# Router inputs of four chunks computed inside the last twelve attention steps, and the router loop in turns

## The chip, the core and the metric

The kernel runs on one core of a Trainium2 chip. The metric is device microseconds of the whole execution; the number compared is the median of several runs. The profiled execution is one of these runs, with a record of every instruction.

## The reference

One transformer block on 4 sequences of 1024 tokens with 128 features. The tokens are counted through as 4096 rows, 32 tiles of 128 or 8 chunks of 512.

```python
x = layernorm(x + attention(x))          # 16 heads of 8, softmax(q k / sqrt(8) - slope_h |i - j|) v, then W_out
aff = x @ centroids.T                    # 64 experts
_, idx = top_k(aff + expert_biases, 8)
w = sigmoid(aff[idx]); w = w / (sum(w) + 1e-8)
cw[token, idx] = w
h = silu(x @ W_up[e])                    # every expert for every token
out = layernorm(x + silu(x @ Ws_up) @ Ws_down + sum_e cw[:, e] * (h @ W_down[e]))
```

## The kernel before

**Stages.** Attention runs in 16 groups (a sequence and four heads each) of 16 steps, NSTEP = 256. Then comes the router, which gives the matrix cw (token by expert), and then the experts: 264 units of 512 tokens by a pair of experts, the shared expert's four units first in each half of the tokens. All queues are written out by hand: each engine has its own instruction stream, and the engines meet at semaphores (`wait_ge`, `then_inc`).

**An attention step s.** TensorE issues four score matmuls (`scores(s, i)`, into three banks in turn), with `p_t_v(s - 2)`, probabilities times V, between the third and the fourth. ScalarE takes each score bank with an exponential (L1031). GpSimd multiplies the diagonal blocks of the probabilities (L1446); `p_t_v` waits for that and for the four exponentials of its step. Through most of the steps TensorE and VectorE also work two steps and more ahead on the maximum pass: score tiles in the two halves of `ring_a`, reduced on VectorE (L1166). This pass ends twelve steps before attention does, and `ring_a` is free from there on. Every eighth step ScalarE copies the finished sums (`take_u`, L1004), the sync engine turns them through memory, VectorE inverts the denominators (`invert_sums`, L1192), and `den_back` brings them back. When a chunk's sums are complete, GpSimd multiplies (`normalise_att`, L1399), TensorE applies W_out (`project_out`, L776), and VectorE adds the result to x1 (`add_rows`, L1197).

**The first layer norm.** Per chunk: statistics (L1201, L1206) on VectorE, variance plus eps (L1215), a power of -1/2 on GpSimd (`inverse_root`, L1405), one Newton step of four operations on VectorE (L1217 to L1220), and the normalisation tile by tile (L1226). Chunks 0 to 5 (EARLY = 6) have their moments in the last twelve steps and one `inverse_std` of 24 columns; their tiles are normalised on VectorE in the last three steps. Chunks 6 and 7 end with attention; ScalarE normalises two of their four tiles each (`norm`, L1047).

**The router.** A chunk passes through: four transposes on TensorE (L843), a rounded copy x_hi on ScalarE (L1057), the remainder x_lo on VectorE (L1291), the affinities as three matmuls x_hi·cent_hi, x_hi·cent_lo, x_lo·cent_hi (L859), a copy with the bias added on ScalarE (aff_t, L1063), four transposes back (L872), a sigmoid on ScalarE (L1070), `route` on VectorE (the top eight, the mask, the sum and its reciprocal, L1269 to L1282), the product cw on GpSimd (L1473), transposes (L883) and a copy to cw_t on ScalarE (L1081), and from there to memory. Each engine has a loop over `c`, in which chunk c is turned, the affinities of c - 1, the routing of c - 2 and the cw of c - 4 are done. x_hi and x_lo are also the experts' inputs. The experts' loop begins on TensorE with `up` (L902), after all routings; the weights per token come back as `cb`, first used by the fifth unit.

Memory: the tiles of attention (`stack`, `probs` and others) and those of the router and the experts lie in the same place. `stack` has three buffers of 20 KB a partition; the last group of heads uses the first.

## Time and profile before

| | |
|---|---|
| median of 3 runs | 1166.37 us (1163.34 to 1168.54) |
| the profiled execution | 1163.36 us |
| its span (first to last instruction) | 1161.5 us |
| mean granted TensorE clock | 0.965 of full speed |
| busy: TensorE, VectorE, ScalarE, GpSimd | 92%, 89%, 80%, 27% of the span |

The profiled execution has 1.9 us around its span. Times in the rows below count from the start of the span. Busy shares are averages over stages with different limits, and the stage that the change touches is a small part of the span.

### The profile page before, as it was taken

To read this page: it belongs to the slowest core of one execution; us is meant where nothing else is said; L and a number is where in the kernel's file an instruction comes from. 1 tells how busy PE (TensorE), PEld (TensorE's weight loads), DVE (VectorE), ACT (ScalarE), POOL (GpSimd) and SP (SyncE) were. 2 spreads that over 40 slices of the span, in tenths; PEclk is the share of its full clock that TensorE was granted. 3 is DMA by queue.
4 is the path that set the end of the run, shared out by engine and by line. 5 is a ranking of instruction groups with operands and counts; after the bars stand their busy time and mean duration, and the time that the engine had idled before them with its cause. 6 is when DMAs were issued, how large, how long until landed. Compare 5 with 4: busy or idle time off the path is not lost. (4 is left out here: it accounts for less than half of the span.)

```text
span 1161.5 us, 22923 instructions
## 1 busy us (share of the span) xinstructions
PE 1072.3 (92%) x7560; PEld 565.3 (49%) x7560; DVE 1036.7 (89%) x2010; ACT 934.4 (80%) x1780; POOL 307.9 (27%) x452
## 2 busy tenths in 40 slices
PE   6569999999999999999999987599999998999993
PEld 3223333333333333333333324478888875777772
DVE  3579999999999999999999965979999998999996
ACT  6438888888888888888888886588888877888883
POOL 3513344644344443443443334100000000000001
PEclk9769999999999999999999998899999999999997
DMA  5862445343434334443432001256566644666661
GB/s 170 226 164 71 134 129 149 108 125 99 120 113 113 110 102 104 116 114 115 114 98 86 26 23 52 98 204 234 227 232 249 238 151 175 233 227 238 241 218 37
DMA packets 89122, 167.99 MB, mean 145 GB/s; under 512 B 21028, under 2 KB 52772, under 8 KB 80292
## 3 DMA queue, kind: packets, MB, share of 16 engines
q1 hardware_dynamic: 88072, 165.72, 45.3%
q8 instruction: 61, 1.00, 0.4%
q10 hardware_dynamic: 932, 0.80, 0.2%
q14 instruction: 57, 0.47, 0.1%
HBM read 138.95 MB, written 26.74 MB: 143 GB/s over the span
## 5 line engine op out<-in xcount | busy, mean ns | idle before, releaser
L1166 DVE CUSTOM_DVE_ANT_0 junk<-ring_a,corr_add_sb 128x1024 bf16<-128x1024 f32 x512 | 601.9, 1218 | 39.4 <-PE ring_a L722 28.4
L1031 ACT ACTIVATE probs<-banks 128x512 f32<-128x512 f32 x1024 | 536.9, 603 | 94.7 <-PE banks L752 83.7
L752 PE MATMUL banks<-stack 60*128 60x128 bf16 (+3 forms) x1792 | 315.1, 289 | 11.5 <-DMA stack<-max_rows 6.3
L1446 POOL TENSOR_TENSOR probs<-probs,corr_mul_sb 128x256 f32<-128x256 f32 x256 | 187.3, 732 | 386.1 <-ACT probs L1031 385.6
L768 PE MATMUL banks<-probs,v_stage 128*32 128x512 f32 x2048 | 273.4, 606 | 2.5
L752 PEld LDWEIGHTS banks<-stack 60*128 60x128 bf16 x1792 | 128.5, 94 | 289.3 <-ACT probs L1031 256.1
L709 PE MATMUL ring_a<-stack 58*128 58x512 bf16 x512 | 200.0, 392 | 13.8 <-DVE row_max L1166 12.3
L902 PE MATMUL banks<-x_hi,w_two 128*128 128x512 f32 x528 | 210.2, 399 | 0.0
L722 PE MATMUL ring_a<-stack 58*128 58x128 bf16 (+2 forms) x1280 | 202.0, 255 | 0.0
L1324 DVE TENSOR_TENSOR hid_w<-cb,hid 128x512 f32<-128x512 f32 x256 | 177.3, 693 | 26.1 <-ACT hid L1089 1.2
L1089 ACT ACTIVATE hid<-banks 128x512 f32<-128x512 f32 x264 | 158.4, 600 | 48.4 <-PE banks L902 45.9
L1331 DVE TENSOR_TENSOR hid_lo<-hid_w,hid_hi 128x512 fp32r<-128x512 f32 x264 | 180.8, 685 | 0.3
L923 PE MATMUL ring_a<-hid_hi,w_two 128*128 128x512 f32 x528 | 167.6, 399 | 7.8 <-DVE hid_lo L1331 7.6
L1095 ACT CAST hid_hi<-hid_w 128x512 fp32r<-128x512 f32 x264 | 162.1, 614 | 9.5 <-DVE hid_w L1324 9.5
L1405 POOL TENSOR_TENSOR rstd<-var_eps,minus_half 128x4 f32<-128x4 f32 (+3 forms) x6 | 12.4, 2063 | 399.8 <-DVE var_eps L1215 399.8
L902 PEld LDWEIGHTS banks<-x_hi,w_two 128*128 128x128 f32 x528 | 100.2, 190 | 23.9
L923 PEld LDWEIGHTS ring_a<-hid_hi,w_two 128*128 128x128 f32 x528 | 90.3, 189 | 43.5 <-DVE hid_lo L1331 27.0
L902 PE MATMUL banks<-x_lo,w_two 128*128 128x512 f32 x264 | 104.9, 397 | 0.0
L923 PE MATMUL ring_a<-hid_lo,w_two 128*128 128x512 f32 x264 | 104.1, 394 | 0.0
L722 PEld LDWEIGHTS ring_a<-stack 58*128 58x128 bf16 x1280 | 86.0, 95 | 9.5 <-issue 0.3
L709 PEld LDWEIGHTS ring_a<-stack 58*128 58x128 bf16 x512 | 47.7, 93 | 70.5 <-DVE row_max L1166 59.7
L768 PEld LDWEIGHTS banks<-probs,v_stage 128*32 128x32 f32 x2048 | 40.4, 108 | 56.0 <-issue 38.3
(96 smaller groups left out, 639.3 us busy)
## 6 DMA issues: line engine op xcount, KB each, us to landing
cb<-cw_dram SPq DMA_DIRECT2D x64, 1024.0 KB, 5.0
part_raw<-w_dram SPq DMA_DIRECT2D x66, 256.0 KB, 5.1
stack<-k_dram SPq DMA_DIRECT2D x94, 96.0 KB
stack<-k_dram SPq DMA_DIRECT2D x31, 288.0 KB
w_dram<-part_raw SPq DMA_DIRECT2D x33, 256.0 KB, 3.6
u_dram<-part_raw SPq DMA_DIRECT2D x32, 256.0 KB, 3.1
stack<-q_dram SPq DMA_DIRECT2D x30, 192.0 KB
stack<-q_dram SPq DMA_DIRECT2D x90, 64.0 KB
```

Of the source, the lines that this page charges most:

```text
L709: nc.tensor.matmul(ring_a[:, entry % 2, 512 * g:512 * g + 512], stack[64 * g:64 * g + ROWS_A, n % 3, at:at + 128], stack[64 * g:64 * g + R ...
L722: last = nc.tensor.matmul(ring_a[:, entry % 2, 512 * u + 128 * lo:512 * u + 128 * lo + width], stack[64 * u:64 * u + ROWS_A, n % 3, at:at ...
L752: last = nc.tensor.matmul(banks[:, entry % 3, 128 * lo:128 * lo + width], stack[64 * kh:64 * kh + ROWS_B, n % 3, kc:kc + 128], stack[64 * ...
L768: last = nc.tensor.matmul(bank_u[32 * h:32 * h + 32, :], v_stage[:, n % 2, key_tile(s, h), h, :], probs[:, s % NP_SLOTS, h, :], start=t == ...
L902: last = nc.tensor.matmul(banks[:, v % 4, :], w, x[:, tok:tok + 512], start=m == 0, stop=m == 2)
L923: last = nc.tensor.matmul(acc[:, q, :], w, h[:, v % 4, :], start=p < 0 and m == 0, stop=p == E // 2 - 1 and m == 2)
L1031: nc.scalar.activation(probs[:, s % NP_SLOTS, i, :], banks[:, b_entry["st", s, i] % 3, :], ACT.Exp).then_inc(st_free, 1)
L1095: nc.scalar.copy(hid_hi[:, v % 4, :], hid_w[:, v % 2, :]).then_inc(hi_done, 1)
L1166: nc.vector.tensor_tensor_reduce(out=junk[:, entry % 2, :], in0=ring_a[:, entry % 2, :], in1=corr_add[:, h, 896 - 128 * qt:896 - 128 * qt ...
L1324: nc.vector.tensor_tensor(hid_w[:, v % 2, :], cb[:, n % 3, 512 * q:512 * q + 512], hid[:, v % 2, :], ALU.mult).then_inc(hw_done, 1)
L1331: nc.vector.tensor_tensor(hid_lo[:, v % 4, :], hid_w[:, v % 2, :], hid_hi[:, v % 4, :].bitcast(f32), ALU.subtract).then_inc(lo_done, 1)
L1446: nc.gpsimd.tensor_tensor(blk, blk, mul, ALU.mult).then_inc(diag_done, 1)
```

## The change

Four chunks (AHEAD = 4) are turned, rounded and multiplied with the centroids inside the last twelve attention steps (244 to 255; LAST = 244). Moments are taken two chunks to a step, in steps 244 to 246, with two variances, and two roots and Newton steps (16 and 8 columns). VectorE normalises the tiles of chunks 0 to 5 in steps 247 to 251. TensorE transposes chunk c behind the last score matmul of step 249 + c, into the halves of `ring_a` that the maximum pass has left, and computes its affinities behind step 251 + c. ScalarE copies x_hi of chunk c behind the second exponential of step 250 + c, and the first two aff_t behind the last exponential of steps 252 and 253. VectorE takes the remainders in steps 250 to 253. GpSimd does the roots in steps 246 and 247 and the split of the centroids in step 248. To leave `stack`'s first buffer alone, hid_hi, hid_lo and hid (20 KB together) are placed ahead of x_hi.

The router's loops run over `k`, in turns: turn k routes chunk k, turns chunk k + 4 and computes the affinities of chunk k + 3. The projections of chunks 6 and 7 stand in turns 0 and 1; VectorE has a block for each (`late_chunk`), with the Newton step and the normalisation one turn later. Two more roots follow from this, so later ones have numbers one higher.

In the diff below the order is that of the file: tiles, TensorE, ScalarE, VectorE, GpSimd.

```diff
+        hid_hi = sb("hid_hi", [128, 4, 512], f32r)
+        hid_lo = sb("hid_lo", [128, 4, 512], f32r)
+        hid = sb("hid", [128, 2, 512])
         x_hi = sb("x_hi", [128, T], f32r)
         x_lo = sb("x_lo", [128, T], f32r)
-        cw_t = sb("cw_t", [64, N_CHUNK, 512])
-        cb = sb("cb", [128, 3, 2048])
         cent_hi = sb("cent_hi", [128, 2 * E], f32r)
         cent_lo = sb("cent_lo", [128, 2 * E], f32r)
         aff_t = sb("aff_t", [128, 2, 512])
+        cw_t = sb("cw_t", [64, N_CHUNK, 512])
+        cb = sb("cb", [128, 3, 2048])
...
         def pr_of_step(s):
-            return [c for c in range(N_CHUNK - 1) if pr_step(c) == s]
+            return [c for c in range(EARLY) if pr_step(c) == s]
+        EARLY, AHEAD = 6, 4
+        LAST = NSTEP - 12
...
+            def turn_x(c, psum):
+                pe.wait_ge(normed_d, c + 1)
+                if c >= EARLY:
+                    pe.wait_ge(normed_a, c - EARLY + 1)
+                if c == 0:
+                    pe.wait_ge(a_free, A_ENTRIES)
+                if c >= 2:
+                    pe.wait_ge(xt_lo, c - 1)
+                if AHEAD <= c < AHEAD + 2:
+                    pe.wait_ge(st_free, B_ENTRIES)
+                for t in range(4):
+                    last = nc.tensor.transpose(psum[:, 128 * t:128 * t + 128], x1[:, 4 * c + t, :], ident32[:, :])
+                last.then_inc(xt_full, 1)
+            def affinities(n):
+                if n == 0:
+                    pe.wait_ge(cent_split, 2)
+                pe.wait_ge(xt_lo, n + 1)
+                if n >= 2:
+                    pe.wait_ge(aff_sb, n - 1)
...
+                    last = nc.tensor.matmul(ring_a[:, n % 2, 512:1024], w[:, :], x[:, tok], start=m == 0, stop=m == 2)
+                last.then_inc(afft_full, 1)
...
                 for c in pr_of_step(s):
                     project_chunk(c)
+                if LAST + 5 <= s < LAST + 9:
+                    turn_x(s - LAST - 5, ring_a[:, (s + 1) % 2, 0:512])
+                if LAST + 7 <= s < LAST + 11:
+                    affinities(s - LAST - 7)
...
-            for c in range(N_CHUNK + 4):
...
+            for k in range(N_CHUNK + 2):
+                if k < N_CHUNK:
+                    pe.wait_ge(aff_sb, k + 1)
+                    if k == 0:
                         pe.wait_ge(st_free, B_ENTRIES)
+                    if k == 1:
+                        pe.wait_ge(u_taken, NJ)
+                    if k >= 2:
+                        pe.wait_ge(aff_taken, k - 1)
                     for t in range(4):
+                        last = nc.tensor.transpose(ring_u[:, k % 2, 128 * t:128 * t + 128],
+                                                   aff_t[:, k % 2, 128 * t:128 * t + 128], ident32[:, :])
                     last.then_inc(aff_full, 1)
+                if k + AHEAD < N_CHUNK:
+                    turn_x(k + AHEAD, ring_b[:, k % 2, :])
+                if k and k + AHEAD - 1 < N_CHUNK:
+                    affinities(k + AHEAD - 1)
+                if k < 2:
+                    pe.wait_ge(xt_lo, AHEAD)
+                    project_out(EARLY + k, ring_a[:, k, 0:512], [pr_full])
+                n = k - 2
                 if n >= 0:
                     pe.wait_ge(cw_done, n + 1)
...
+                    if i == 1 and LAST + 6 <= s < LAST + 10:
+                        take_x(s - LAST - 6, ring_a[:, s % 2, 0:512])
+                    if i == HG - 1 and LAST + 8 <= s < LAST + 10:
+                        take_affinities(s - LAST - 8)
...
+            for k in range(N_CHUNK + 2):
+                if k < N_CHUNK:
+                    act.wait_ge(aff_full, k + 1)
...
                                          ACT.Sigmoid).then_inc(sig_done, 1)
+                if k + AHEAD < N_CHUNK:
+                    take_x(k + AHEAD, ring_b[:, k % 2, :])
+                if k + 2 < N_CHUNK:
+                    take_affinities(k + 2)
+                if 1 <= k < 3:
+                    act.wait_ge(rstd_done, k + 2)
+                    norm(EARLY + k - 1)
+                if k == N_CHUNK - 1:
                     nc.scalar.activation(warm[:, :], ident32[:, 0:1], ACT.Silu)
                     round_parts(0)
                     round_parts(1)
-                n = c - 4
+                n = k - 2
                 if n >= 0:
                     act.wait_ge(cwt_full, n + 1)
                     nc.scalar.copy(cw_t[:, n, :], ring_a[0:E, n % 2, 0:512]).then_inc(cwt_sb, 1)
...
-                elif NSTEP - 12 <= s < NSTEP - 6:
-                    moments(s - (NSTEP - 12))
-                elif s == NSTEP - 6:
-                    dve.wait_ge(dve_chain, steps[0])
-                    inverse_std(0, slice(0, 4 * EARLY))
-                elif s >= NSTEP - 3:
-                    for c in range(2 * (s - NSTEP + 3), 2 * (s - NSTEP + 3) + 2):
-                        normalise_tiles(range(4 * c, 4 * c + 4))
+                elif s < LAST + 3:
+                    for c in range(2 * (s - LAST), 2 * (s - LAST) + 2):
+                        moments(c)
+                    if s > LAST:
+                        dve.wait_ge(dve_chain, steps[0])
+                        variance(slice(0, 16) if s == LAST + 1 else slice(16, 24))
+                elif s == LAST + 3:
+                    newton_step(0, slice(0, 16))
+                    normalise_tiles(range(0, 4))
+                elif s == LAST + 4:
+                    normalise_tiles(range(4, 8))
+                    newton_step(1, slice(16, 24))
+                elif s == LAST + 5:
+                    normalise_tiles(range(8, 12))
+                    normalise_tiles(range(12, 16))
+                elif s < LAST + 8:
+                    c = s - LAST - 2
+                    normalise_tiles(range(4 * c, 4 * c + 4))
+                    remainder_of_x(s - LAST - 6, ring_a[:, s % 2, 0:512])
+                elif s < LAST + 10:
+                    remainder_of_x(s - LAST - 6, ring_a[:, s % 2, 0:512])
                 if s % 8 == 4 and s >= 12:
                     invert_sums((s - 12) // 8)
...
+            def late_chunk(c):
+                dve.wait_ge(pr_full, c - EARLY + 1)
+                add_rows(c, ring_a[:, c % 2, 0:512]).then_inc(pr_taken, 1)
+                dve.wait_ge(pr_taken, c - EARLY + 1)
+                link(statistics(c))
+                link(aggregate(c))
+                variance(slice(4 * c, 4 * c + 4))
+            for k in range(N_CHUNK):
+                route(k)
+                if k == 0:
                     invert_sums(NJ - 1)
+                if k + AHEAD < N_CHUNK:
+                    remainder_of_x(k + AHEAD, ring_b[:, k % 2, :])
+                if k == 0:
+                    late_chunk(EARLY)
+                elif k == 1:
+                    newton_step(2, slice(4 * EARLY, 4 * EARLY + 4))
+                    normalise_tiles(range(4 * EARLY + 2, 4 * EARLY + 4))
+                    late_chunk(EARLY + 1)
+                elif k == 2:
+                    newton_step(3, slice(4 * EARLY + 4, 4 * EARLY + 8))
+                    normalise_tiles(range(4 * EARLY + 6, 4 * EARLY + 8))
...
+            def split_centroids():
+                pool.wait_ge(a_free, A_ENTRIES)
+                nc.gpsimd.tensor_copy(cent_hi[:, :], cent[:, :]).then_inc(cent_split, 1)
+                pool.wait_ge(cent_split, 1)
+                nc.gpsimd.tensor_tensor(cent_lo[:, :], cent[:, :], cent_hi[:, :].bitcast(f32), ALU.subtract
+                                        ).then_inc(cent_split, 1)
...
-                if s == NSTEP - 5:
-                    inverse_root(0, slice(0, 4 * EARLY))
+                if s == LAST + 2:
+                    inverse_root(0, slice(0, 16))
+                elif s == LAST + 3:
+                    inverse_root(1, slice(16, 24))
+                elif s == LAST + 4:
+                    split_centroids()
             normalise_att(N_CHUNK - 2)
...
+            inverse_root(2, slice(4 * EARLY, 4 * EARLY + 4))
             normalise_att(N_CHUNK - 1)
             for c in range(N_CHUNK):
+                if c == 1:
+                    inverse_root(3, slice(NT - 4, NT))
                 pool.wait_ge(sel_done, c + 1)
```

## Rows read from the trace of the kernel before

**Rows 1.** busy us of each engine in two stretches, clock, DMA

```profile
680.00:700.00 20.00, 16.60 (x126) 5.12 (x130) 8.49 (x54) 17.69 (x37) 7.23 (x10) 1.00 0.08 24
...
720.00:740.00 20.00, 12.55 (x62) 10.47 (x62) 14.47 (x78) 10.14 (x19) 4.14 (x5) 0.76 0.12 34
```

**Rows 2.** ScalarE timeline: start, length, operation, count, idle before it

```profile
706.03 2.07 ACT L1031 ACTIVATE probs<-banks 128x512 f32<-128x512 f32 x4 [0.33 <-PE banks L752]
...
708.43 0.60 ACT L1031 ACTIVATE probs<-banks 128x512 f32<-128x512 f32 x1 [0.33 <-PE banks L752]
...
710.31 0.59 ACT L1004 COPY part_raw<-banks 128x512 f32<-128x512 f32 x1 [1.29 <-PE banks L768]
...
721.96 1.28 ACT L1070 ACT_TABLE_LOAD   x1
```

**Rows 3.** TensorE's timeline, attention's end to the first expert matmul

```profile
706.69 0.39 PE L752 MATMUL banks<-stack 60*128 60x384 bf16 x2 [0.47 <-ACT probs L1031]
...
715.48 0.76 PE L859 MATMUL ring_a<-x_hi,cent_hi 128*128 128x512 f32 x1 [2.41 <-DVE x L1197]
...
746.44 0.50 PE L859 MATMUL ring_a<-x_hi,cent_hi 128*128 128x512 f32 x1 [1.53 <-DVE x_lo L1291]
...
747.68 0.60 PE L883 MATMUL ring_a<-ident_sb,cw 128*64 128x128 f32 x4
...
756.18 0.78 PE L902 MATMUL banks<-x_hi,w_two 128*128 128x512 f32 x1
```

**Rows 4.** VectorE's timeline, from the moments to the last routing

```profile
686.16 0.84 DVE L1201 BATCH_NORM_STATS2 stats<-x 128x6 f32<-128x128 f32 x4
...
703.50 0.70 DVE L1217 SCALAR_TENSOR_TENSOR newton<-var_eps,rstd 128x24 f32<-128x24 f32 x1 [14.70 <-POOL rstd L1405]
...
705.52 8.55 DVE L1226 TENSOR_SCALAR x<-x,mean_var,rstd 128x128 f32<-128x128 f32 x24
...
714.75 0.62 DVE L1197 TENSOR_TENSOR x<-ring_a,x 128x512 f32<-128x512 f32 x1
...
718.03 0.16 DVE L1217 SCALAR_TENSOR_TENSOR newton<-var_eps,rstd 128x4 f32<-128x4 f32 x1 [1.13 <-POOL rstd L1405]
...
718.82 1.29 DVE L1291 TENSOR_TENSOR x_lo<-banks,x_hi 128x512 fp32r<-128x512 f32 x2
...
723.74 0.62 DVE L1269 MAX8 top<-banks 128x8 f32<-128x64 f32 x4 [3.63 <-ACT sig L1070]
...
749.08 0.61 DVE L1269 MAX8 top<-banks 128x8 f32<-128x64 f32 x4
...
751.86 0.61 DVE L1269 MAX8 top<-banks 128x8 f32<-128x64 f32 x4
```

**Rows 5.** GpSimd's timeline, attention's end and the router

```profile
686.46 0.73 POOL L1446 TENSOR_TENSOR probs<-probs,corr_mul_sb 128x256 f32<-128x256 f32 x1 [0.86 <-ACT probs L1031]
...
703.43 1.41 POOL L1446 TENSOR_TENSOR probs<-probs,corr_mul_sb 128x256 f32<-128x256 f32 x2
...
720.01 1.28 POOL L1399 TENSOR_TENSOR att_c<-part_raw 128x512 f32<-128x512 f32 x1 [2.02 <-DMA part_raw<-r_dram]
```

**Rows 6.** groups of GpSimd instructions by line and shape, whole span (busy, mean ns)

```profile
L1405 POOL TENSOR_TENSOR rstd<-var_eps,minus_half 128x8 f32<-128x8 f32 x2 | 3.3, 1637 | 182.1 <-DVE var_eps L1215 182.1
...
L1405 POOL TENSOR_TENSOR rstd<-var_eps,minus_half 128x16 f32<-128x16 f32 x1 | 2.9, 2900 | 210.9 <-DVE var_eps L1215 210.9
```

**Rows 7.** the normalisation's line (ns, min, median, max)

```profile
L1226 DVE TENSOR_SCALAR x<-x,mean_var,rstd x44: 254/341/1365, 705.5 to 1157.2; 128x128 f32<-128x128 f32 x44
```

**Rows 8.** groups of ScalarE instructions by line and shape between 709 and 757 us

```profile
L1063 ACT ACTIVATE aff_t<-ring_a,e_bias 128x512 f32<-128x512 f32 x8 | 5.5, 688 | 10.9 <-PE ring_a L859 10.8
...
L1057 ACT CAST x_hi<-banks 128x512 fp32r<-128x512 f32 x8 | 4.7, 583 | 6.4 <-PE banks L843 6.4
...
L1070 ACT ACTIVATE sig<-banks 128x256 f32<-128x256 f32 x8 | 3.0, 380 | 1.3 <-PE banks L872 1.0 <-DVE wrec L1282 0.4
...
L1047 ACT ACTIVATE x<-x,shift,rstd 128x128 f32<-128x128 f32 x4 | 1.8, 486 | 1.4 <-DVE shift L1220 1.4
```

More of the change, by code:

```diff
@@ L845, in _ @@
-                    last.then_inc(xt_full, 1)
-                if c == 0:
-                    for n in pr_of_step(NSTEP):
-                        project_chunk(n)
-                n = c - 1
-                if 0 <= n < N_CHUNK:
-                    if n == 0:
-                        pe.wait_ge(cent_split, 2)
-                        pe.wait_ge(a_free, A_ENTRIES)
-                    pe.wait_ge(xt_lo, n + 1)
-                    if n >= 2:
-                        pe.wait_ge(aff_sb, n - 1)
-                    tok = slice(512 * n, 512 * n + 512)
-                    for m, (w, x) in enumerate(((cent_hi, x_hi), (cent_lo, x_hi), (cent_hi, x_lo))):
-                        last = nc.tensor.matmul(ring_a[:, n % 2, 512:1024], w[:, :], x[:, tok], start=m == 0, stop=m == 2)
-                    last.then_inc(afft_full, 1)
@@ L1015, in _, with take_x, take_affinities @@
                               max_rows[:, 0, :]).then_inc(max_in, 16)
+            def take_x(c, psum):
+                act.wait_ge(xt_full, c + 1)
+                nc.scalar.copy(x_hi[:, 512 * c:512 * c + 512], psum).then_inc(xt_hi, 1)
+            def take_affinities(n):
+                act.wait_ge(afft_full, n + 1)
+                if n >= 2:
+                    act.wait_ge(aff_full, n - 1)
+                nc.scalar.activation(aff_t[:, n % 2, :], ring_a[:, n % 2, 512:1024], ACT.Identity,
+                                     bias=e_bias[:, 0:1], scale=1.0).then_inc(aff_sb, 1)
             units_of = [0, 0]
@@ L1222, in inverse_std, with remainder_of_x @@
                 dve.wait_ge(rstd_done, n + 1)
+            def remainder_of_x(c, psum):
+                dve.wait_ge(xt_hi, c + 1)
+                nc.vector.tensor_tensor(x_lo[:, 512 * c:512 * c + 512], psum,
+                                        x_hi[:, 512 * c:512 * c + 512].bitcast(f32), ALU.subtract).then_inc(xt_lo, 1)
             def normalise_tiles(ts):
```

107 lines of the change are left out of this document (17 added, 90 removed).

## Prediction

> **What bounds the kernel now.** I read the busy times by stretch first [rows 1]. Between 680 and 700 us, the end of attention, ScalarE is busy 17.7 of 20 us and TensorE 16.6, VectorE only 8.5: the maximum pass is over and VectorE mostly idles. Between 720 and 740, in the router, nothing is full: VectorE 14.5, TensorE 12.6, ScalarE 10.1, and the granted clock has fallen to 0.76. The change moves work from the second stretch into the first, so two questions decide: what the first can take for nothing, and what then sets the length of the second.
>
> ScalarE's timeline [rows 2] shows the attention step: from 706.03 to 708.43, 2.40 us, four exponentials 0.49 apart (2.07 less the last one's 0.60, by three) and a gap of 0.33 before the last one, which waits for TensorE. TensorE in turn idles 0.47 before its third score matmul, until an exponential ends [rows 3]. The step is a loop through both engines, so per step it hides at most 0.33 us more on ScalarE and 0.47 more on TensorE. What VectorE does hides only if no one in the loop waits for it.
>
> The last exponential ends at 708.43 + 0.60 = 709.03 (call this end E), and the first expert matmul starts at 756.18 [rows 3]. The 47.15 us between are what the change can shorten; the experts behind are untouched. VectorE's timeline [rows 4] shows how the 47 us are spent: 8.55 us of normalising 24 tiles, which ran from 705.52 past E, remainders, waits, and eight routings, 2.78 us apart when nothing is between them (749.08 to 751.86).
>
> **The end of attention, part by part.** Moments come two chunks to a step; VectorE isn't held by the steps, and before had four chunks done at 686.16 [rows 4], so the first variance is ready by about 686.5. GpSimd is inside its multiplication of step 246 then (686.46, 0.73) [rows 5], so the root of 16 columns runs 687.2 to 690.1, 2.90 us [rows 6]. Then the Newton step. In before its first op took 0.70 us while GpSimd multiplied (703.43 to 704.84 [rows 5]), against 0.16 for the same op at 718.03 with GpSimd idle [rows 4]: it waited until GpSimd's op ended. In the new order GpSimd is busy without a break: multiplication of step 247 (to 690.8), root of 8 columns, 1.64 (to 692.5) [rows 6], multiplication of 248 (to 693.2), first centroid copy (to about 693.6). The lower bound is the unhindered 718.03 to 718.82, 0.8 us; the upper has all four ops waiting, ending at 693.6. I take the upper, as that is what the nearest row, the Newton op of before, did. No row shows a power op beside a VectorE op. The Trainium skill (SBUF — State Buffer, "SBUF: two separate sides") states that VectorE and GpSimd hold a shared port pair exclusively for a whole instruction. By that rule the power op blocks as the multiplication does, and the sum is the one below; without it for that op alone the sum would be 2.1 us better.
>
> From 693.6: normalising 24 tiles took 8.55 us with GpSimd active, 0.353 a tile [rows 4]; the fastest took 0.254, the slowest 1.365 [rows 7]. At 0.353: four tiles to 695.0, four more and the second Newton step (0.8) to 697.3, eight to 700.1, four to 701.5, then the first remainder (0.65, half of the pair at 718.82 [rows 4]): x_lo of chunk 0 at 702.2. At the lower bounds it is 690.1 + 0.8 + 20 × 0.254 + 0.8 + 0.65 = 697.5.
>
> TensorE's third transposition (step 251) and its first affinities both wait for that x_lo, ahead of the scores of step 252 in the same queue. Without a wait TensorE would be there at about 699. So VectorE is late and stalls the loop. Transpositions and three affinity matmuls take 1.24 (746.44 to 747.68 [rows 3]), the first score another 0.4: the first exponential of step 252 starts at 702.2 + 0.1 + 1.24 + 0.4 = 703.9, where it started at about 699.3 (from 708.43 back four steps of 2.40, and 0.49 on). That is +4.6. Steps 252 and 253 carry two more ScalarE operations each, 0.58 and 0.69 busy [rows 8], of which about 0.1 overlaps the next operation, as with the exponentials: 4 × 0.49 + 0.49 + 0.58 = 3.0 instead of 2.40, +0.6 each. In all E moves by +5.8. If the x_lo came before 699, TensorE's 1.24 would stick out by 0.8, the copies of steps 250 and 251 cost some 0.5, and with the 1.2 of the next two steps E would move by +2.5: the bounds are +2.5 and +5.8. The centroid split and the small roots are hidden: GpSimd's multiplications run up to 0.5 late, and P·V uses them two steps later.
>
> **The router, from the new E.** Sum of evictions at E + 1.3 (710.31 [rows 2]), 0.59; table load 1.28 (721.96 [rows 2]); sigmoid 0.38 [rows 8]: the first routing starts at E + 3.5. From there VectorE's own queue, with durations of [rows 4]: routing 2.78 (6.3); reciprocal and remainder 0.8 (7.1); projection, statistics and variance of chunk 6, 714.75 to 716.90 (718.03 less its idle 1.13), 2.15 (9.25); routing (12.0); remainder 0.65, Newton 0.8, two tiles 0.6 (14.1), plus 0.6 because GpSimd multiplies chunk 7's attention just then (14.7); chunk 7's block 2.15 (16.85); routing (19.6); remainder, Newton, two tiles 2.05 (21.7). Then a wait: ScalarE's queue has chunk 7's two normalisations (2 × 0.49), a copy to cw_t (0.58, as the equally wide x_hi copies) and only then the fourth sigmoid (0.38) [rows 8], all behind the Newton step at 21.1: 22.9, so 1.2 of waiting. Routing (25.7), remainder (26.3), four routings 11.1 (37.4). The first expert matmul followed the last routing by 756.18 − (751.86 + 2.78) = 1.54: E + 39.0. Before 47.15, so −8.1.
>
> What is hidden there: chunk 7's projection needs its attention. Before, that started at 720.01 [rows 5], 5.3 us behind 714.75, where the reciprocal ahead of it in VectorE's queue had ended. Now the reciprocal ends at E + 6.5, the product at 13.0, TensorE's projection at 14.1; VectorE takes it at 14.7. TensorE's queue stands at that wait from about 8, with the transpositions of the third chunk behind it; they are needed at 16.85. The transfers, the weights' loads and the cb broadcast keep their distance to the end of the routing and are costed at nothing; cover for the broadcast is the four units of the shared expert.
>
> Sum: −8.1 + 5.8 = −2.3 us. Against the profiled execution's 1163.36 (span 1161.5) that is 1161.1. The three runs have their median at 1166.37, 3.0 above that execution, so I forecast 1164.1 for a median, −0.2%.
>
> **Rivals.** (A) VectorE is in time: the Newton ops aren't blocked and tiles go at 0.254. For it: the 0.16 at 718.03 and the 0.254 of the fastest tile; against it: GpSimd's queue is full just then. E moves by only 2.5: −5.6, and without the two waits in the router (0.6 + 1.2) −7.4: 1159.0 to 1160.8.
> (B) Slower: TensorE's clock falls inside attention. While it waits for x_lo it idles around 2 us at step 251 after a shorter wait at 249. Rows on both sides: after 1.53 of idle time at 746.44 the affinities ran at the 2.4 GHz level, after 2.41 at 715.48 at the 1.2 GHz level (0.76 for the first of them instead of 0.50) [rows 3]. TensorE's work of a step is 1.9 plus 1.24; at the low level 6.3 instead of 3.0. One to two such steps cost 3.3 to 6.6: +1.0 to +4.3, 1167.4 to 1170.7. It decides from 2.3 us on.
> (C) It doesn't shorten the router: the hand-overs now run through chunk 7's attention. If the transfers behind the reciprocal take longer than 5.3 by x, VectorE waits x − 0.6 and TensorE's queue, with transpositions, affinities and cw behind it, becomes the chain. VectorE idled 3.6 us before the first routing and 1.1 in a Newton step [rows 4]; keeping 3 more gives +0.7, 1167.1. Against it: the rows add up to a slack of 0.6 there, and the wait inside the Newton step is gone from the order.
>
> **Chances.** Forecast 0.5, A 0.2, B 0.15, C 0.15. About what a measurement of this kernel can tell from no change is 0.5%, 5.8 us: A lies mostly beyond it, and a few of the first case, 0.18 faster; B beyond it in its upper half, 0.09 slower; 0.73 the same. The range reaches into both: from 1158.5 (A's far end) to 1169.0 (half of B); the likeliest case alone has 1162 to 1166.5.
>
> **What would show it.** x_lo of chunk 0 at about 702 and the exponentials of step 252 after it; Newton ops of 0.7 us and more beside the root of 8 columns; E at about 715; ScalarE's table load right behind; routings starting at E + 3.5 and ending at E + 37.4 with one idle stretch of about 1 us before the fourth; the first expert matmul at about 754. Wrong if x_lo is there before 699 (A), if P·V takes about 2 us in steps 252 and 253 (B), or if VectorE waits for chunk 7's projection (C).

## Result and the profile after

The changed kernel took 1161.11 us (median of 12 runs, 1159.39 to 1162.59), the kernel before 1165.15 beside it (12 runs, 1163.34 to 1168.54): a ratio of 0.9967, 95% interval 0.9957 to 0.9977. That is 0.33% faster, 4.0 us, where 0.2% was forecast; it lies inside the range and within the 0.5% that the prediction counts as no difference, though the interval excludes 1. The two profiled executions, 1163.36 before and 1159.66 after, differ by 3.70.

To see where the 3.70 us lie I divided both traces at four moments: the start of the last tile of the maximum pass (A), the end of the last exponential (E), the start of the first routing (R), and the first expert matmul (M). The stretch A to M holds all that the change touches.

| us | A | A to E | E to R | E to M | A to M | M to the end of the span |
|---|---|---|---|---|---|---|
| before | 679.78 | 29.25 | 14.71 | 47.15 | 76.40 | 405.32 |
| after | 679.47 | 32.58 | 3.83 | 39.76 | 72.34 | 405.99 |

So the end of attention grew by 3.33, the router shrank by 7.39, the experts took 0.67 more, and 0.31 was gone before the change's work began: −3.70. The forecast had +5.8 and −8.1. Moments of after are on a clock 0.31 earlier than before's.

What filled E to M, first before, then after (columns: stretch, its length, TensorE, its weight loads, VectorE, ScalarE, GpSimd, granted clock, DMA share, GB/s):

```profile
709.02:756.18 47.16, 28.29 (x149) 21.24 (x145) 37.97 (x184) 22.29 (x42) 10.44 (x15) 0.78 0.29 94
```

```profile
712.05:751.81 39.76, 22.57 (x121) 16.68 (x117) 31.09 (x165) 18.03 (x36) 9.77 (x13) 0.72 0.30 99
```

VectorE has 6.88 us less to do there (31.09 after 37.97), which is nearly all of the 7.39. In A to E its busy time rose from 14.09 to 21.75.

The busy times by fixed stretches, after (the same columns), answer [rows 1]:

```profile
680.00:700.00 20.00, 17.11 (x130) 5.63 (x127) 18.30 (x86) 17.63 (x36) 11.50 (x13) 1.00 0.08 25
...
720.00:740.00 20.00, 12.35 (x49) 9.46 (x49) 17.44 (x89) 6.66 (x14) 5.83 (x7) 0.59 0.18 54
```

VectorE, 8.5 us busy in attention's end before, is now at 18.3, the fullest engine there, and at 17.4 of 20 in the router. The granted clock in 720 to 740 fell from 0.76 to 0.59; over the whole of E to M, which lies earlier in after, it fell from 0.78 to 0.72.

VectorE's timeline, after (start, busy us, line, operation, tiles, count, idle time before it and what ended it), answers [rows 4]:

```profile
689.78 0.70 DVE L1242 SCALAR_TENSOR_TENSOR newton<-var_eps,rstd 128x16 f32<-128x16 f32 x1 [1.07 <-POOL rstd L1446]
...
690.52 0.17 DVE L1243 TENSOR_TENSOR newton<-newton,rstd 128x16 f32<-128x16 f32 x1
690.73 0.17 DVE L1244 SCALAR_TENSOR_TENSOR rstd<-newton,rstd 128x16 f32<-128x16 f32 x1
690.93 0.17 DVE L1245 SCALAR_TENSOR_TENSOR shift<-mean_var,rstd 128x16 f32<-128x16 f32 x1
691.14 3.25 DVE L1256 TENSOR_SCALAR x<-x,mean_var,rstd 128x128 f32<-128x128 f32 x8
...
695.11 3.68 DVE L1256 TENSOR_SCALAR x<-x,mean_var,rstd 128x128 f32<-128x128 f32 x12
...
698.71 0.68 DVE L1251 TENSOR_TENSOR x_lo<-ring_a,x_hi 128x512 fp32r<-128x512 f32 x1
...
715.88 0.62 DVE L1312 MAX8 top<-banks 128x8 f32<-128x64 f32 x4 [9.23 <-PE banks L875]
...
717.46 0.42 DVE L1321 SCALAR_TENSOR_TENSOR sel_sig<-marked,sig 128x256 f32<-128x256 f32 x1
...
723.06 1.50 DVE L1321 SCALAR_TENSOR_TENSOR sel_sig<-marked,sig 128x256 f32<-128x256 f32 x1
...
735.30 0.62 DVE L1312 MAX8 top<-banks 128x8 f32<-128x64 f32 x4 [1.12 <-ACT sig L1082]
...
739.15 0.62 DVE L1312 MAX8 top<-banks 128x8 f32<-128x64 f32 x4 [0.40 <-ACT sig L1082]
...
747.49 0.61 DVE L1312 MAX8 top<-banks 128x8 f32<-128x64 f32 x4
```

GpSimd beside it, after, the same columns, answers [rows 5]:

```profile
689.72 0.73 POOL L1494 TENSOR_TENSOR probs<-probs,corr_mul_sb 128x256 f32<-128x256 f32 x1
...
690.41 1.64 POOL L1446 TENSOR_TENSOR rstd<-var_eps,minus_half 128x8 f32<-128x8 f32 x1
...
723.02 1.26 POOL L1440 TENSOR_TENSOR att_c<-part_raw 128x512 f32<-128x512 f32 x1 [0.36 <-DMA part_raw<-r_dram]
```

Read the two together. The first Newton op (689.78) lasts 0.70, to the end of the multiplication (690.45): it waited, as forecast. The second, third and fourth (690.52 to 691.10) lie wholly inside the root of 8 columns (690.41 to 692.05) and take 0.17 each: the power op did not hold them. The traces of all eleven experiments below show the same, 0.70 for the first and 0.17 or 0.18 for the others. So the Newton step ended by 691.14, not at 693.6, and the remainder of chunk 0 ended at 699.39, not at 702.2. The normalised tiles behind it follow each other at 0.26 us, also beside the power op; only four of these 20 take longer, 0.60 to 0.85, each of them beside a multiplication or subtraction of GpSimd (the one at 692.18, for instance, takes 0.76 beside the multiplication of 692.01 to 692.85). Later, at 723.06, an operation of the second routing takes 1.50 instead of 0.42 (717.46), to 0.28 behind the end of GpSimd's attention product.

TensorE, after, answers [rows 3]:

```profile
699.54 0.63 PE L801 MATMUL ring_a<-ident_sb,x 128*128 128x128 f32 x4 [0.65 <-DVE x_lo L1251]
...
701.32 1.07 PE L769 MATMUL banks<-probs,v_stage 128*32 128x512 f32 x8
...
724.42 2.04 PE L777 MATMUL ring_a<-w_out,att_c 128*128 128x128 f32 x8 [3.27 <-POOL att_c L1440]
...
734.56 1.09 PE L801 MATMUL banks<-ident_sb,x 128*128 128x128 f32 x4 [3.85 <-DVE x L1256]
...
751.81 0.77 PE L913 MATMUL banks<-x_hi,w_two 128*128 128x512 f32 x1
```

ScalarE, after, answers [rows 2]:

```profile
701.21 1.08 ACT L1053 ACTIVATE probs<-banks 128x512 f32<-128x512 f32 x2 [1.60 <-PE banks L753]
...
704.36 1.08 ACT L1053 ACTIVATE probs<-banks 128x512 f32<-128x512 f32 x2
...
709.92 2.13 ACT L1053 ACTIVATE probs<-banks 128x512 f32<-128x512 f32 x4 [0.48 <-PE banks L753]
...
713.49 0.59 ACT L1015 COPY part_raw<-banks 128x512 f32<-128x512 f32 x1 [1.44 <-PE banks L769]
...
714.10 1.28 ACT L1082 ACT_TABLE_LOAD   x1
```

The transposition of step 251 waited 0.65 for x_lo (699.54); the first exponential of step 252 started at 701.21, which on before's clock is +2.2, not +4.6. The table load follows the sum's eviction at once (714.10), as forecast. In the router TensorE waits in long pieces, 3.27 and 3.85, and its four transpositions take 1.09 at 734.56 where they took 0.63 at 699.54: it runs at the 1.2 GHz level.

### The profile page after: what moved, and what is told of

Same layout as the page of the kernel before. It is cut to its first block and busy times, and to the rows that moved or that the text cites. A ratio compares the mean times of both kernels' runs of the same rounds, so it can differ in the third digit from the quotient of the medians.

```text
span 1157.8 us, 22928 instructions
## 1 busy us (share of the span) xinstructions
PE 1073.0 (93%) x7560; PEld 570.5 (49%) x7560; DVE 1037.4 (90%) x2015; ACT 932.7 (81%) x1780; POOL 307.4 (27%) x453
## 5 line engine op out<-in xcount | busy, mean ns | idle before, releaser
L1446 POOL TENSOR_TENSOR rstd<-var_eps,minus_half 128x8 f32<-128x8 f32 (+2 forms) x7 | 12.7, 1821 | 406.2 <-DVE var_eps L1237 406.2
L934 PEld LDWEIGHTS ring_a<-hid_hi,w_two 128*128 128x128 f32 x528 | 97.0, 188 | 35.5 <-DVE hid_lo L1372 12.4
```

The source lines that it names most:

```text
L934: last = nc.tensor.matmul(acc[:, q, :], w, h[:, v % 4, :], start=p < 0 and m == 0, stop=p == E // 2 - 1 and m == 2)
```

## Experiments

All are edits of the changed kernel. Ratios are to the kernel before on the same chip (medians there 1163.59 for the first four, 1164.31 for the next four, 1164.91 for the last three). Single executions differ by several us in when attention's end begins (A lay between 676.92 and 683.27 in the profiled ones), so where kernels differ by 1 or 2 us the stretches of the trace carry the verdict and the ratio only accompanies it.

| | A to E | E to R | E to M | A to M | M to end | median | ratio (95%) |
|---|---|---|---|---|---|---|---|
| after | 32.58 | 3.83 | 39.76 | 72.34 | 405.99 | 1161.11 | 0.9967 (0.9957–0.9977) |
| e1 remainder first | 31.90 | 3.83 | 39.19 | 71.09 | 406.89 | 1158.04 | 0.9949 (0.9937–0.9961) |
| e2 remainder late | 35.64 | 3.83 | 39.57 | 75.21 | 406.32 | 1164.76 | 1.0007 (0.9996–1.0017) |
| e3 table early | 32.60 | 2.48 | 39.32 | 71.92 | 406.26 | 1160.54 | 0.9965 (0.9951–0.9979) |
| e4 extra matmuls | 32.58 | 3.83 | 38.91 | 71.49 | 404.74 | 1158.39 | 0.9950 (0.9937–0.9962) |
| e5 sigmoid order | 32.60 | 3.82 | 39.53 | 72.13 | 406.12 | 1159.57 | 0.9958 (0.9943–0.9973) |
| e6 fifth ahead | 32.59 | 3.83 | 39.03 | 71.62 | 406.89 | 1160.49 | 0.9964 (0.9950–0.9977) |
| e7 affinities after | 30.84 | 5.33 | 40.92 | 71.76 | 405.39 | 1159.90 | 0.9964 (0.9951–0.9977) |
| e8 e1+e3+e4+e6 | 31.90 | 2.48 | 37.85 | 69.75 | 405.08 | 1156.01 | 0.9932 (0.9917–0.9947) |
| e9 copies after | 32.23 | 3.67 | 39.35 | 71.58 | 405.44 | 1160.45 | 0.9960 (0.9946–0.9974) |
| e10 e9+e1+e4+e6 | 31.55 | 3.66 | 37.24 | 68.79 | 404.39 | 1155.28 | 0.9919 (0.9906–0.9933) |
| e11 routing between | 31.55 | 3.66 | 41.38 | 72.93 | 405.51 | 1160.16 | 0.9962 (0.9949–0.9974) |

E to M has a scatter that no edit made. GpSimd's product of chunk 7 starts when a transfer lands: 7.1 us behind R in after and e6, 7.5 to 7.7 behind it in e1, e2, e4, e5, e7, e9 and e10. In the first two it meets an operation of 128x256 on VectorE and adds 1.0 to 1.1 us to it (723.06 above), in the others a small one, and adds 0.5 to 0.7. The third routing then starts 13.45 and 13.41 us behind R in the first two and 13.08 to 13.24 in the others. So up to 0.4 us of a difference in E to M belongs to this.

The attention steps are told by the time from one step's first exponential to the next one's (the last step's to E):

| step | 251 | 252 | 253 | 254 | 255 |
|---|---|---|---|---|---|
| before | 2.39 | 2.39 | 2.39 | 2.39 | 2.50 |
| after | 4.15 | 3.14 | 2.97 | 2.59 | 2.13 |
| e1 | 3.48 | 3.14 | 2.97 | 2.60 | 2.13 |
| e7 | 3.47 | 2.45 | 2.40 | 2.45 | 2.50 |
| e9 | 4.15 | 3.14 | 2.40 | 2.44 | 2.49 |

**Is VectorE late, and what does lateness cost? (e1, e2)** The theory: TensorE's wait for x_lo in step 251 is the whole of it, and E moves by what x_lo moves. The rival: VectorE has slack, and the growth of attention's end is TensorE's and ScalarE's added work alone.

```diff
-                    normalise_tiles(range(4 * c, 4 * c + 4))
                     remainder_of_x(s - LAST - 6, ring_a[:, s % 2, 0:512])
+                    normalise_tiles(range(4 * c, 4 * c + 4))
```

> VectorE takes the remainder of chunk c ahead of the four normalisations of steps 250 and 251, so x_lo of chunk 0 is there about 1.2 us earlier (at 698.2 instead of 699.4). Theory (TensorE's wait of 0.65 us for this x_lo, and ScalarE's gap of 1.60 behind it, are part of what the end of attention pays): the wait at the third transposition goes, attention ends about 0.65 us earlier, and the whole kernel is 0.5 to 0.7 us faster than the changed kernel. Rival (the added matmuls and copies alone set the steps): the wait goes and turns up in front of the next score matmul, and the end of attention stays within 0.2 us.

The wait is gone and E came 0.68 earlier, the 0.65 that TensorE had waited. TensorE's and ScalarE's timelines of e1:

```profile
698.46 0.39 PE L753 MATMUL banks<-stack 60*128 60x512 bf16 x1
698.77 0.66 PE L801 MATMUL ring_a<-ident_sb,x 128*128 128x128 f32 x4
```

```profile
700.49 1.09 ACT L1053 ACTIVATE probs<-banks 128x512 f32<-128x512 f32 x2 [0.92 <-PE banks L753]
```

No wait stands before the transposition, and 0.92 of ScalarE's gap remains: TensorE's own 1.29 us of transposition and affinities ahead of the scores (698.77 to 700.06). E to M is shorter by 0.57 as well, but 0.33 of that is the scatter named above, and most of the rest is the wait before the fifth routing, 0.12 instead of 0.40, in a trace whose clock in 720 to 740 was 0.66 (0.59 in after). The opposite edit puts both remainders behind all tiles:

```diff
                 elif s < LAST + 8:
-                    c = s - LAST - 2
-                    normalise_tiles(range(4 * c, 4 * c + 4))
-                    remainder_of_x(s - LAST - 6, ring_a[:, s % 2, 0:512])
+                    if s == LAST + 6:
+                        normalise_tiles(range(16, 20))
+                        normalise_tiles(range(20, 24))
+                    else:
+                        remainder_of_x(0, ring_a[:, 0, 0:512])
+                        remainder_of_x(1, ring_a[:, 1, 0:512])
```

> The other dose: both remainders only after the normalisation of chunks 4 and 5, so x_lo of chunk 0 comes about 1.4 us later (700.8). Theory: TensorE's wait grows from 0.65 to about 2 us, attention ends 1.3 to 1.5 us later, the kernel is that much slower than the changed one. Rival (the added work alone sets the steps): no move beyond 0.2 us. If TensorE's clock falls behind the longer wait, as the prediction's slower rival has it, P times V takes about 2 us in step 252 and the loss is 3 us or more.

Measured from A, x_lo came 1.5 later and E 3.06 later: the rival falls, but half of the loss is not the wait, which grew by 1.51. TensorE's timeline of e2, and the stretch behind the wait:

```profile
703.15 0.63 PE L801 MATMUL ring_a<-ident_sb,x 128*128 128x128 f32 x4 [2.16 <-DVE x_lo L1251]
...
705.61 1.93 PE L769 MATMUL banks<-probs,v_stage 128*32 128x512 f32 x8
...
709.63 1.07 PE L769 MATMUL banks<-probs,v_stage 128*32 128x512 f32 x8
```

```profile
703.00:706.00 3.00, 2.85 (x16) 1.35 (x20) 0.60 (x2) 0.71 (x2) 0.00 (x0) 0.68 0.00 0
```

After 2.16 us without work the granted clock is 0.68 over 3 us, and the next P·V takes 1.93 instead of 1.07, the 1.2 GHz level. Rival B is a real mechanism of this place. After 0.65 of idle time it did not appear, after 2.16 it did; the change as made stayed on the good side. This order is 2.87 us longer from A to M, and its ratio of 1.0007 leaves nothing of the gain.

**Does the router start sooner if the table load leaves its head? (e3)** The theory, VectorE's queue sets the router: all of the 1.3 us reaches M. The rival, C of the prediction: chunk 7's attention and its transfers are then late.

```diff
+            nc.scalar.activation(warm[:, :], ident32[:, 0:1], ACT.Sigmoid)
             take_u(NJ - 1)
```

> One sigmoid of a 128x1 column on ScalarE ahead of the last copy of sums, so that the table load of 1.28 us falls into the 1.44 us in which ScalarE waits for the last P times V. Theory (VectorE's own queue from the first routing on is the router's length): the first routing starts 1.2 to 1.3 us earlier and the first expert matmul comes that much earlier, as everything behind follows; the kernel gains 1.1 to 1.3 us. Rival (the chain through chunk 7's attention, its transfers and TensorE's queue is what ends last): the first routing comes earlier, VectorE then waits for chunk 7's projection, and less than 0.4 us is left.

R came 1.35 earlier, M only 0.44. VectorE, TensorE and GpSimd of e3, in this order:

```profile
712.00 0.63 DVE L1313 MAX8 top<-banks 128x8 f32<-128x64 f32 x4 [7.89 <-ACT sig L1083]
...
721.17 1.26 DVE L1244 TENSOR_TENSOR newton<-newton,rstd 128x4 f32<-128x4 f32 x1
722.47 0.54 DVE L1245 SCALAR_TENSOR_TENSOR rstd<-newton,rstd 128x4 f32<-128x4 f32 x1
...
724.64 0.69 DVE L1217 TENSOR_TENSOR x<-ring_a,x 128x512 f32<-128x512 f32 x1 [0.80 <-PE ring_a L777]
```

```profile
722.56 2.04 PE L777 MATMUL ring_a<-w_out,att_c 128*128 128x128 f32 x8 [5.95 <-POOL att_c L1441]
```

```profile
721.15 1.26 POOL L1441 TENSOR_TENSOR att_c<-part_raw 128x512 f32<-128x512 f32 x1 [2.37 <-DMA part_raw<-r_dram]
```

Follow the releasers backwards: VectorE waits 0.80 for the projection, the projection for att_c, att_c 2.37 for a transfer. The product starts 11.63 us behind E here and 10.97 in after: the transfers did not follow the earlier reciprocal. It now meets two operations of a Newton step, which take 1.26 and 0.54 where the same step takes 0.16 each with GpSimd idle [rows 4]. Behind both, the third routing has lost 1.31 of the 1.35; the 0.44 at M are those of the fifth routing, which no longer waits (0.40 in after). Rival C's mechanism exists, and there is next to no slack ahead of it: VectorE did not wait for this projection in after's trace, but by 0.12 in those of e1, e2, e4, e5, e7 and e9.

**What does the low clock in the router cost? (e4)** Matmuls into a free bank, whose product nothing reads, before TensorE's long waits.

```diff
+            def keep(psum, n):
+                for _ in range(n):
+                    nc.tensor.matmul(psum, cent_hi[:, :], x_hi[:, 0:512], start=True, stop=True)
...
+                if k == 3:
+                    keep(ring_b[:, 1, :], 7)
...
+                if k == 1:
+                    keep(ring_b[:, 0, :], 6)
...
+                if k >= 7:
+                    keep(ring_b[:, 0, :], 4 if k == 7 else 6)
```

> TensorE gets 29 matmuls of 512 columns, whose results nobody reads, in front of four of its waits in the router: 6 before chunk 7's projection, 7 before the last transposition of x, 16 before the last three transpositions of cw. Theory (TensorE's lower clock in the router costs time only where its operations stand between VectorE's or in front of the first expert matmul): the granted clock between 720 and 740 us rises from 0.59 to 0.8 or more, the wait of 0.40 before the fifth routing goes, the last transposition of cw takes 0.6 instead of 1.06 us and the first units run at the higher level: 1 to 2 us faster than the changed kernel. Rival (the clock is off the path): same within 0.4 us. Third case: the added matmuls run at the low level, 0.43 apart, and stand in the way: up to 1 us slower.

Two stretches of e4 (columns as above), and TensorE's first expert matmul there:

```profile
720.00:740.00 20.00, 11.63 (x51) 9.31 (x51) 17.72 (x93) 7.01 (x16) 5.05 (x6) 0.79 0.18 54
740.00:760.00 20.00, 15.91 (x83) 11.86 (x82) 15.65 (x78) 13.20 (x26) 3.06 (x5) 0.96 0.61 207
```

```profile
754.76 0.48 PE L923 MATMUL banks<-x_hi,w_two 128*128 128x512 f32 x1
```

The clock in 720 to 740 rose from 0.59 to 0.79; the two executions stand 3.8 us apart there, and over the whole of E to M it rose from 0.72 to 0.87. E to M lost 0.85: 0.26 at the wait before the fifth routing (0.14 is left of 0.40) and 0.33 between the last routing's end and M (1.13 instead of 1.46); the rest is the scatter named above. The experts lost 1.25, as they begin at the 2.4 GHz level (0.48 for the first matmul, 0.77 in after at 751.81). All traces bear that out: the eighth unit's first operation on ScalarE starts 9.58 or 9.59 us behind M with the extra matmuls (e4, e8, e10, e11), and 10.61 to 11.20 without. But it does not explain the 0.67 that the experts took more than before. Before hands over at the low level too (0.78 at 756.18 [rows 3]), and its eighth unit starts at 10.83 where after's starts at 11.04: that is 0.21. By the 128th unit the distance is 0.91; why it grows, and is 0.67 at the end, no run shows.

**Whose is the wait before the fourth routing? (e5, e6)** The forecast: the fourth sigmoid stands behind chunk 7's normalisation in ScalarE's queue. e5 moves only that normalisation behind the sigmoid; e6 also puts the fifth chunk's transposition back (turn_back(4)) and its sigmoid (take_sigmoid(4)) ahead of chunk 7's copies; turn_back and take_sigmoid hold what stood in line.

```diff
+                if k == 3:
+                    act.wait_ge(rstd_done, 4)
+                    norm(EARLY + 1)
...
-                if 1 <= k < 3:
-                    act.wait_ge(rstd_done, k + 2)
-                    norm(EARLY + k - 1)
+                if k == 1:
+                    act.wait_ge(rstd_done, 3)
+                    norm(EARLY)
```

> ScalarE does the fourth sigmoid ahead of chunk 7's normalisation and not behind it. VectorE's wait of 1.12 us before the fourth routing goes. Theory (VectorE's waits count as they stand): 1.1 us faster. Rival (TensorE's queue is just behind: the fifth chunk's transposition back stands behind the transposition of chunk 7 and two more operations at the low clock, and the fifth sigmoid came 0.40 late already): the wait moves to the fifth routing, which grows from 0.40 to about 1.5 us, and the kernel is the same within 0.3 us.

```diff
-                if k < N_CHUNK:
...
+                if k < N_CHUNK and k != 4:
+                    turn_back(k)
+                if k == 3:
+                    turn_back(4)
...
+                if k == 3:
+                    act.wait_ge(rstd_done, 4)
+                    norm(EARLY + 1)
+                    take_sigmoid(4)
```

> As the run with the fourth sigmoid first, and in addition the fifth chunk's transposition back on TensorE and its sigmoid on ScalarE stand ahead of the transposition of chunk 7. Both waits of VectorE, 1.12 and 0.40 us, should go: the last routing ends 1.5 us earlier, and the kernel is 1.2 to 1.5 us faster than the changed one. If the run with the sigmoid alone shows nothing and this one shows it, the path there runs through TensorE's queue.

VectorE's first operation of the fifth routing in e5, and of the sixth in e6:

```profile
741.31 0.62 DVE L1315 MAX8 top<-banks 128x8 f32<-128x64 f32 x4 [1.61 <-ACT sig L1082]
```

```profile
743.52 0.62 DVE L1324 MAX8 top<-banks 128x8 f32<-128x64 f32 x4 [0.91 <-ACT sig L1086]
```

In e5 the fourth routing waits for nothing and the fifth 1.61 instead of 0.40: the place of the wait was as forecast, but it is one chain, and the wait moves down it. E to M is 0.23 shorter, but that stands already at the third routing, ahead of the edit, and is the scatter. In e6 1.12 and 0.40 are gone, 0.91 appears before the sixth, and E to M is 0.73 shorter.

**What do the affinities inside attention bring? (e7, e9)** e7 leaves the transpositions in attention and puts all affinities behind it; e9 keeps chunks 0 and 1's affinity matmuls in attention and moves their copies on ScalarE, and all of chunks 2 and 3's affinities, behind it.

```diff
-                if LAST + 7 <= s < LAST + 11:
-                    affinities(s - LAST - 7)
             for s in range(NSTEP - LAG, NSTEP):
                 p_t_v(s)
+            affinities(0)
+            affinities(1)
...
+                if k < 2:
+                    affinities(k + 2)
...
-                    if i == HG - 1 and LAST + 8 <= s < LAST + 10:
-                        take_affinities(s - LAST - 8)
             take_u(NJ - 1)
+            take_affinities(0)
+            take_affinities(1)
```

> The x parts of four chunks stay in the last attention steps, but their affinities and the first two aff_t copies come after attention. Theory (the two pairs of ScalarE operations in steps 252 and 253 cost 0.6 us each, TensorE's affinities another 0.3 to 0.5): attention ends 1.3 to 1.8 us earlier; the first routing then waits for two affinities (0.8 us each) and two copies (0.7), partly in the time of the table load, and starts 2.0 to 2.5 us further from attention's end: 0.3 to 1 us slower than the changed kernel. Rival (the affinities were hidden in attention's steps): attention's end stays within 0.4 us and the kernel is 2 us or more slower.

A miss: e7 is not longer, but 0.58 shorter from A to M, of which 0.37 is the scatter. E comes 1.74 earlier, and the router gives back 1.16 (1.53 without the scatter). That part of the change costs at least what it brings, so the gain is that of the rest: the tiles, the transpositions and the copies of x_hi, and the router's new order. No run parts these from each other.

```diff
-                if LAST + 7 <= s < LAST + 11:
+                if LAST + 7 <= s < LAST + 9:
                     affinities(s - LAST - 7)
...
+                if k < 2:
+                    affinities(k + 2)
...
-                    if i == HG - 1 and LAST + 8 <= s < LAST + 10:
-                        take_affinities(s - LAST - 8)
+            take_affinities(0)
+            take_affinities(1)
             take_u(NJ - 1)
```

> Only two of the four affinities (chunks 0 and 1) stay inside attention; their aff_t copies stand between the last exponential and the last copy of sums, where ScalarE waited 1.44 us, and the affinities of chunks 2 and 3 follow in the router's turns 0 and 1. Theory (each aff_t copy costs a step 0.6 us because ScalarE and TensorE have no room left in steps 252 and 253, and room is there right behind): attention ends 1.2 to 1.7 us earlier, the first routing starts as far behind its end as before (3.8 us), and the stretch from the last maximum tile to the first expert matmul, 72.34 us in the changed kernel, becomes 70.7 to 71.2. Rival (the steps give the time back elsewhere, or the two affinities in the turns delay TensorE): less than 0.5 us is left.

Another miss: taking the two aff_t copies, and two of the four affinities, out of the last steps moved E by only 0.35. ScalarE of e9, at the place where it had been busy without a gap:

```profile
703.93 1.08 ACT L1055 ACTIVATE probs<-banks 128x512 f32<-128x512 f32 x2 [1.60 <-PE banks L753]
...
707.07 1.08 ACT L1055 ACTIVATE probs<-banks 128x512 f32<-128x512 f32 x2 [0.59 <-PE banks L753]
...
714.31 1.26 ACT L1037 ACTIVATE aff_t<-ring_a,e_bias 128x512 f32<-128x512 f32 x2
```

Where the first copy stood there is now a wait of 0.59 for TensorE, and step 252 takes 3.14 us with that copy and without it. TensorE's transposition and affinities ahead of the scores set this step: in e7, which has no affinities there but keeps the transposition and the copy of x_hi, it takes 2.45. The two engines are nearly equally full, so relieving one brings little. Step 253, which e9 frees of a copy and of affinities, falls from 2.97 to 2.40, and 254 by 0.15; the last step takes 0.36 longer in return.

**Can the pieces be put together? (e8, e10, e11)** e8 is e1, e3, e4 and e6 in one; e10 is e9, e1, e4 and e6, without the early table; e11 is e10 with VectorE's queue written out so that chunks 6 and 7 stand between other routings, and TensorE's third transposition back ahead of chunk 7's projection.

> Four edits together: remainder first, early table load, fourth and fifth sigmoid ahead, and the 29 added matmuls on TensorE. If they act on different waits they add up to 3 to 5 us against the changed kernel, 1156 to 1158 us on the scale of 1161; if one path stands behind another, what is left is about the largest single one of them.

> The same edit together with the remainder first, the fourth and fifth sigmoid ahead and the 29 added matmuls, but without the early table load. The run of four edits had 69.75 us from the last maximum tile to the first expert matmul, with VectorE waiting 1.0 us for chunk 7's projection because the early table load brought the first routing forward and the transfers of chunk 7 not. Theory (from there on chunk 7's transfers set the pace, not the first routing): the later first routing costs at most 0.4, attention's end brings 1.2 to 1.5, so 68.5 to 69.0. Rival (VectorE's queue still sets the pace): the table load's 1.3 is lost and the two cancel, 69.5 to 70.

VectorE of e8, then of e10 (its first routing):

```profile
726.56 0.69 DVE L1239 TENSOR_TENSOR x<-ring_a,x 128x512 f32<-128x512 f32 x1 [1.00 <-PE ring_a L777]
```

```profile
715.83 0.63 DVE L1336 MAX8 top<-banks 128x8 f32<-128x64 f32 x4 [8.72 <-ACT sig L1098]
```

In e8 the one wait left is the projection of chunk 7 (1.00), rival C again, behind two Newton operations beside the product (1.24 and 0.54), as in e3. In e10 the router of VectorE has none: from 715.83 to the last routing's end, 748.29, are 32.46 us of its own work, where after took 34.47. At attention's end the gains add up (0.68 of e1 and 0.35 of e9 make the 1.03 by which E is earlier), and e10, at 1155.28 us (0.9919, 0.9906 to 0.9933), beats both kernels, the changed one by 0.48% of the kernel before, 5.6 us.

```diff
-                if k and k + AHEAD - 1 < N_CHUNK:
+                if k and k != 3 and k + AHEAD - 1 < N_CHUNK:
                     affinities(k + AHEAD - 1)
+                if k == 1:
+                    turn_back(2)
...
+                if k == 3:
+                    turn_back(4)
+                    affinities(6)
```

> As the run before, and the third routing stands ahead of chunk 7's block on VectorE, the fourth ahead of its Newton step, with the transpositions, affinities and sigmoids that they need moved ahead on TensorE and ScalarE. If VectorE's waits for chunk 7 were all that was left, its queue now runs without a wait from the first routing to the last, 32 to 32.5 us, and the stretch is 0.5 to 1 us shorter than in the run before. If it is the same, the waits had been covered by later slack.

e11 is 4.14 longer than e10 from A to M, 3.93 of it in one place, VectorE's first operation of the sixth routing:

```profile
743.22 0.62 DVE L1339 MAX8 top<-banks 128x8 f32<-128x64 f32 x4 [3.93 <-ACT sig L1100]
```

VectorE's new order made chunk 7's remainder later, TensorE's affinities of chunk 7 wait for that, and the transposition back that the sixth routing needs stands behind them in TensorE's queue: the wait moved from one queue to the next.

## Why the prediction came out as it did

The direction was right and the time lay within the range; the size, −2.3 forecast and −3.7 in the traces, was off mainly through one term. That the distance is only 1.4 is in part luck: attention's end came out 2.5 better than forecast, the router and the experts 0.7 worse each, and 0.3 lies ahead of the change's work.

**The Newton step, the term that failed.** It was put at "all four ops waiting, ending at 693.6"; it ended by 691.14 (691.45 on before's clock), 2.15 earlier. The row it leaned on, an op that waited through a multiplication, held for the multiplication (0.70 at 689.78) but not for the power op (0.17 at 690.52). By the rule of the Trainium skill (SBUF — State Buffer, "SBUF: two separate sides"), a GpSimd operation that reads SBUF and a VectorE operation with two inputs there exclude each other for a whole instruction; the measurement differs for the root and decides here, while it agrees for the products with two tensors at 689.72 and 723.02. The alternative named beside the term, "2.1 us better", is what happened, but I had not let it carry the forecast. Of rival A, one half was thereby true (the power op does not block). The other half, tiles at 0.254, held for 16 of the 20 tiles, which follow each other at 0.26; the four beside a multiplication or subtraction of GpSimd brought the sum to 3.25 + 3.68 = 6.93 us, 0.346 each, beside the 0.353 forecast. So the mean was right, and it is a mixture.

**The stall of attention.** Its place (step 251, for x_lo of chunk 0) was right, and that E follows x_lo was confirmed by e1 (−0.68 for 0.65). Its size follows the term above: the first exponential of step 252 at +2.2 instead of +4.6.

**The copies, +0.6 each in steps 252 and 253.** The sum came out (E moved 1.1 more behind 701.21; 1.2 forecast), but by luck: step 252 grew by 0.75, and as much without its aff_t copy (e9), because TensorE's transposition and affinities hold it, which I had counted only for step 251. Steps 253 and 254 grew by 0.58 and 0.20, and the last one shrank by 0.37.

**The router, −8.1 forecast, −7.39 measured.** The first routing began at E + 3.83 (3.5), the wait before the fourth was 1.12 (1.2), and the hand-over from the last routing's end to M was 1.46 in both traces. The missing 0.7 is the first routing's 0.33 and an unforeseen wait of 0.40 before the fifth, of which 0.14 was left with the higher clock of e4. GpSimd's attention product stood elsewhere than forecast, and cost 1.08 in the second routing (723.06) instead of 0.6 in a Newton step; that left no trace in the sum, as the third routing began 13.45 behind R, 13.35 forecast.

**The experts, costed at nothing.** They took 0.67 more. The clock at the hand-over, worth 1.25 in e4, accounts for 0.21 of it; the cause of the rest stays open.

**Rivals.** B did not occur (P·V took 1.07 at 701.32, and the clock was 1.00 from 680 to 700), but with an x_lo 1.5 us later it did (e2), after an idle time of 2.16, which lies between the 1.53 and 2.41 that the prediction had read on either side. C did not occur in this trace, but it decides as soon as the router starts 1.35 earlier (e3, e8), and six of the other traces show its first 0.12 us; the slack of 0.6 that was counted there is all but used up.

## What to carry to other kernels

Before moving work under a loop that two engines share, add it to both engines' steps: taking two copies off the fuller one brought 0.35 where 1.2 or more was expected, as the other was nearly as full. When a wait goes, follow its chain one step on; the 1.12 before the fourth routing became 1.61 before the fifth. Putting the late producer first, one line moved (e1), gave back 0.68 of the 3.33 by which attention's end had grown, and four small edits together (e10) shortened the stretch by 3.55 us more, nearly the 4.06 of the change itself.

## What the runs showed of the hardware

A power op on GpSimd over 128x8 (1.64 us) left three operations of VectorE with two tensor inputs at 0.17 each, in all twelve traces of the changed order, while multiplications of two tensors (0.73 and 1.26 us) stretched such operations to 0.70 and 1.50, the latter even 0.28 past GpSimd's recorded end. Normalisations of one tensor went on at 0.26 us apart beside the power op, and took 0.60 to 0.85 beside a multiplication or subtraction. Why they differ was not tried. TensorE's granted clock fell to the 1.2 GHz level inside a dense stretch after a single idle time of 2.16 us (e2), but not after one of 0.65.
